# First weight products with the low parts last, one transfer of a half tile's maxima, and rewritten orders in a two-layer attention and mixture kernel

### What is the reference?

```python
x = x + attention_a(layernorm(x))   # w_qkv, b_qkv, w_dense, b_dense
x = x + ffn(layernorm(x))
x = x + attention_b(layernorm(x))   # Wq, Wk, Wv, Wo
x = x + ffn(layernorm(x))
```

### Which lines change?

Three things. (1) For tile 0 the two QKV halves go through `first_qkv`: per half of the chunks, hi x hi once the high parts are there (`chunk_hi`), then low activations x high weights; the products with the weights' low parts come last. 4 extra matmuls of `keep_warm` stand between the halves of QKV00 (5 before), `WARM_START` is 11 (15 before), `WARM_SECOND` 5 (7 before). (2) A half tile's maxima reach QT by one DMA whose destination is both rows, in place of two; the waits on `shift_ready` count 16 in place of 32. (3) All five orders are rewritten, with the same steps in them.

```diff
-WARM_START, WARM_SECOND, WARM_CHUNK, WARM_SCORES = 15, 7, 5, 2
+WARM_START, WARM_SECOND, WARM_CHUNK, WARM_SCORES = 11, 5, 4, 2
...
-                    for e in (0, 1):
-                        row, rows = SLOT * e + SHIFT, NJ // 2
-                        sp.dma_start(QT[row:row + 1, n % QRING, 2 * hf:2 * hf + 2, :].rearrange("r p c -> r (p c)").bitcast(F32),
-                                     minus_max[rows * e:rows * (e + 1), hf, :]).then_inc(shift_ready[half_index(n, hf)], 16)
+                    sp.dma_start(QT[SHIFT::SLOT, n % QRING, 2 * hf:2 * hf + 2, :].rearrange("r p c -> r (p c)").bitcast(F32),
+                                 minus_max[:, hf, :]).then_inc(shift_ready[half_index(n, hf)], 16)
...
-                    if unit in FIRST_PRODUCTS and k % 2 == 0:
-                        if unit == FIRST_PRODUCTS[0] and k:
-                            keep_warm(WARM_CHUNK, *zeros)
-                        wait_split(pe, 2 * unit[2] + k // 2)
...
+            def first_qkv(hf):
+                unit, x, first = ("QKV", 0, hf), tile_columns(0), hf * W_HALF
+                dst, cut = bank(unit)[:, 0:W_HALF], slice(first, first + W_HALF)
+                open_unit(unit)
+                wait_turned(("xT", 0))
+                for half in (0, 1):
+                    if (hf, half) == (0, 1):
+                        keep_warm(WARM_CHUNK, *zeros)
+                    pe.wait_ge(chunk_hi, 2 * hf + half + 1)
+                    pieces = (2 * half, 2 * half + 1)
+                    for k in pieces:
+                        nc.tensor.matmul(dst, xT_hi[:, k, x], w_hi[:, k, cut], start=(k == 0), stop=False)
+                    wait_low(("xT", 0))
+                    for k in pieces:
+                        nc.tensor.matmul(dst, xT_lo[:, k, x], w_hi[:, k, cut], start=False, stop=False)
+                for k in range(KT_HID):
+                    if k % 2 == 0:
+                        wait_split(pe, 2 * hf + k // 2)
+                    ins = nc.tensor.matmul(dst, xT_hi[:, k, x], w_lo[:, k, cut], start=False, stop=(k == KT_HID - 1))
+                close_unit(ins, unit)
```

More of the change, by code:

```diff
@@ L247 @@
     "tensor": spelled("tensor",
-        "cdcdddgwhghhhhhihghcjhjjijhdhcdgjhjjhkijdgjhjjhhkjhjhjjihgjhkhjjhkhjjhjjhjihjhoohdjjhhjjkjhjgjjhkhjjihjhkkjhjj"
-        "hjjhkjhojojhjjgjirkhjjhkkjjjhshjjjrjhjkkhjjhojhoujjjijsvJjjjkkjjrujjvjjsjCjjJjDjjjjkkkkCodoDuGvJdrgsCvuGJDghhh"
-        "ChdhhGDihdhGjjgjihhjhjjhkhjjhjkhjghjhjijhjhjjkkjjjhhjjjhjjhjjhjjkkkjjiojjojjjkjjjjkjjjkjjjrjjjkksoouvJrsvuJ"),
+        "cdcdgwhdhghdghhihhhchijjdhjcdgjhjhjhkjihjgdjhhjjkjhgjihkhjhjjhjhkhoojjhjhjjihjhjhkkhjjjhgjjhdjjhjhjjjijhhkkjhh"
+        "jjkhjjhojhjojjgjjjrihkkkhjjjhhjjrjsjjhjjhsjjjhjhujviJjokkkkjjjojuCjjjvjjJjjrDjsjjjjCkkkkudoodvJrGDsgCvuGJDhhhg"
+        "ChdDhiGhdhGhjgjhijhjhjhkhjjjhjjhjhkgjjjihhjjkkhjjjhjhjjhjjhjjhjjjojijjkkkjjjojjkjjjkjjjkjjjrjjkksoouvJrsvuJ"),
     "vector": spelled("vector",
-        "abIaIbcIIdcdefedfdahabhhehhfhhbhechfhdhecdhefhlfdhhhhhhlhhhhhhhhelhofdhhhephqhlhhhhhhfohlprhhqlhshhrhhthopqsJt"
-        "AlBrCJsDABlCtEFdoepqfDJAEBrdesFtCfJABhDhhEChFhhdDhEeFfhdehhhhfhhhhhlhhhhhlhhoplqrlsntopqrJstJ"),
+        "abcIaIbdeIIfcdaeahfdhbehfdhhhehhcfhbdhcdehhfhehlfdhhhlhhhhhlhohhhhehfhhlhdhhphhhhqhhehfolphqrhhhrshhtshhJlAtBo"
+        "pqlCJArBsCDEtldopqeFJAdrBfDseEtFCfJAhDBhhCEFhdhDEheFhfdhehhhfhhhhhlhhhhhhhhlolpqrlsntopqrJstJ"),
     "scalar": spelled("scalar",
-        "bIIcbIIcffgwgfibgcjfijIbjjcgjfjfijIjgIjjjjjjnijgjjjjjjnijjfjIjnjjjjjgjjfijjIjjjjjjjnqjjjgijrjjjqnjjjjjjjjrjnIs"
-        "jIjujjisjjjjjqjjjurjBIjjjCjjsjjDjnjjBCnFdDufqGdrBgFsCfuGDgBCFdGDiFfdGgijjjjjfjjjjIIgjjijjjjjnjjjjjjjjjjjjjinjj"
-        "jjjjjjjjjjjqjjjjjjnrnsuqrsu"),
+        "bcIIbIIcfgfgfgbiwcfIibjjcjgfjjjjifgjnjIjjjginjjjjjIjjjjijjjfjjgnjjjjjjjnijjIjjjjIjqjfjjjjgjijjrqIjjjnjrjjjsjjj"
+        "jjjujiIjInsjBjjjjujCjjjqjjrDjjBjsjnjCjdFnudqIrGfDBgsFCufGDBgCFdDiGFdfGgjijjjfjjjjjjjgjijjjjnIjjjjjjjjjjjjjijjj"
+        "njjjjjjjjnjjjqjjjjjrnsuqrsu"),
     "gpsimd": spelled("gpsimd",
-        "aaddadaeddIdIndIndpneIneIqpnqnIpAqIeIDAnndpqDAdADdDdInInpqnpq"),
+        "aaddaddaIddeedIennnedIpInpIqqnIAnIIpqADnndpqADdADIdDdnInpnqpq"),
     "sync": spelled("sync",
-        "iHHiHiHiiHiiHHiHJJJiHiHiiJJJ"),
+        "HiHiiHiHiiHHiHHJiJHiJJHiiiJJ"),
 }
@@ L808, in _ @@
                     if n:
-                        act.wait_ge(shift_ready[half_index(n - 1, hf)], 16 * 2)
+                        act.wait_ge(shift_ready[half_index(n - 1, hf)], 16)
                     drain(step, minus_max[:, at[1], :], bank(step)[0:NJ, 0:P], -1.0)
@@ L849, in _ @@
             uses_seen, turned_seen = [0] * WORK_BANKS, [0]
-            FIRST_PRODUCTS = [("QKV", 0, 0), ("QKV", 0, 1)]
             def open_unit(unit, needs=()):
@@ L926, in tile_columns @@
                 return slice(n % 2 * P, (n % 2 + 1) * P)
+            def first_qkv(hf):
[18 more added lines that the diff above has]
+                close_unit(ins, unit)
             def qkv(n, hf):
+                if n == 0:
+                    first_qkv(hf)
+                    return
                 x, w = (xT_hi, xT_lo), (w_hi, w_lo)
@@ L989, in score @@
                 if i == 0 and c == 0:
-                    pe.wait_ge(shift_ready[half_index(n, hf)], 16 * 2)
+                    pe.wait_ge(shift_ready[half_index(n, hf)], 16)
                 if s >= SCORE_BANKS:
```

### What did one profiled run look like?

The page is one execution under the profiler, slowest core; times in us unless marked ns, Lnnn a source line. Parts: engine busy times, 40 slices in busy tenths (PEclk is TensorE's granted clock), DMA queues, the critical chain, the costliest instruction groups (busy, mean ns, idle before and its releaser), DMA issues.

```text
span 221.4 us, 4045 instructions; the slowest of 8 cores (219.5 to 221.4 us)
## 1 busy us (share of the span) xinstructions
PE 210.4 (95%) x1331; PEld 149.4 (67%) x1331; DVE 164.3 (74%) x486; ACT 141.0 (64%) x299; POOL 82.0 (37%) x131
## 2 busy tenths in 40 slices
PE   6989989999999999999999999999999989999973
PEld 5769667875668645747685856998785655636961
DVE  2367887899999899899856346686968989362852
ACT  2552859588865796668757973576368868387120
POOL 3734370733540281924433922352120451103020
PEclk9999999999999999999999999999999999999997
DMA  5996005033002000031012000000023000000011
GB/s 113 239 254 139 7 6 189 0 104 99 3 3 73 1 1 3 0 99 49 0 19 79 3 24 0 3 25 0 0 53 118 26 4 0 15 14 0 0 47 47
DMA packets 7539, 10.30 MB, mean 47 GB/s; under 512 B 2176, under 2 KB 4304, under 8 KB 7520
## 3 DMA queue, kind: packets, MB, share of 16 engines
q1 hardware_dynamic: 7520, 10.06, 16.2%
HBM read 8.91 MB, written 0.52 MB: 43 GB/s over the span
## 4 chain that ended last, share of the span: by engine, by line
PE 72%; DVE 8%; ACT 5%; DMA 5%; POOL 4%; issue 2%; SPq 2%; ACTq 0%; DVEq 0%
PE scores L997 12%; PE work L967 11%; PE ctx_ps L1016 11%; PE work L913 9%; PE work L919 8%; PE work L915 8%; PE work L895 6%; PE scores L1002 4%; DMA probs<-in_w 4%; POOL w_lo L616 2%; DVE rowmax L1230 2%; POOL x_sb L566 1%; ACT QT L659 1%; DMA QT<-minus_max 1%; PE work L1097 1%
## 5 line engine op out<-in xcount | busy, mean ns | idle before, releaser
L768 ACT ACTIVATE probs<-scores 128x512 f32<-128x512 f32 (+1 forms) x128 | 66.2, 571 | 22.3 <-PE scores L997 13.8
L997 PE MATMUL scores<-QT,KT 128*128 128x512 f32 (+1 forms) x128 | 48.3, 434 | 0.6 <-DMA QT<-minus_max 0.6
L967 PE MATMUL work<-KT,QT 128*128 128x384 f32 (+11 forms) x144 | 44.2, 383 | 1.7 <-DVE rowmax L1230 0.8
L1226 DVE CUSTOM_DVE_ANT_0 work<-work,seen_sb 128x288 f32<-128x288 f32 (+7 forms) x64 | 34.8, 604 | 0.7 <-PE work L967 0.4
L967 PEld LDWEIGHTS work<-KT,QT 128*128 128x128 f32 x144 | 25.6, 190 | 13.7 <-issue 5.1
L997 PEld LDWEIGHTS scores<-QT,KT 128*128 128x128 f32 x128 | 23.5, 190 | 12.4 <-ACT probs L768 8.0
L1016 PE MATMUL ctx_ps<-probs,V 128*32 128x512 f32 (+1 forms) x256 | 30.1, 574 | 0.0
L557 POOL TENSOR_TENSOR rstd<-veps,neghalf 128x1 f32<-128x1 f32 x14 | 8.3, 595 | 40.4 <-DVE veps L1145 34.3
L580 POOL TENSOR_TENSOR rot<-qk,sin_sb 128x160 f32<-128x160 f32 (+1 forms) x24 | 12.6, 547 | 28.1 <-DVE qk L1169 18.9
L588 POOL TENSOR_TENSOR cT_lo<-ctx_turned,cT_hi 128x256 fp32r<-128x256 f32 x11 | 8.3, 755 | 38.0 <-ACT cT_hi L695 38.0
L1230 DVE TENSOR_REDUCE rowmax<-work 128x2 f32<-128x128 f32 (+7 forms) x48 | 19.8, 462 | 2.5 <-PE work L976 2.5
(11 more groups left out here) (132 smaller groups left out, 440.6 us busy)
## 6 DMA issues: line engine op xcount, KB each, us to landing
stage<-in_w SPq DMA_DIRECT2D x6, 384.0 KB, 4.3
stage<-in_wd SPq DMA_DIRECT2D x4, 512.0 KB, 3.6
stage<-in_wf SPq DMA_DIRECT2D x2, 536.0 KB, 4.0
x_sb<-in_x SPq DMA_DIRECT2D x4, 256.0 KB, 6.1
probs<-in_w SPq DMA_DIRECT2D x2, 384.0 KB, 8.3
x_own<-x_sb SPq DMA_DIRECT2D x4, 128.0 KB, 2.5
b_sb<-in_b SPq DMA_DIRECT2D x2, 192.0 KB, 8.5
QT<-minus_max SPq DMA_DIRECT2D x24, 4.0 KB
```

The source lines that it names most:

```text
L768: nc.scalar.activation(probs[:, s % RING, lo:hi], scores[:, s % SCORE_BANKS, lo:hi], ACT.Exp).then_inc(exp_done, 1)
L967: ins = nc.tensor.matmul(bank(unit)[:, 0:len(gs) * keys], QT[:, n % QRING, q, j * P:(j + 1) * P], KT[:, gs[0]:gs[-1] + 1, 0:keys], start=T ...
L997: ins = nc.tensor.matmul(scores[:, s % SCORE_BANKS, lo:hi], KT[:, g, i * P:(i + 1) * P], QT[:, n % QRING, g // 2, lo:hi], start=True, stop ...
L1226: drained(nc.vector.tensor_tensor_reduce(bank(unit)[:, 0:keys], bank(unit)[:, 0:keys], seen[:, BANK - keys:BANK], 1.0, MASKED, ALU.add, AL ...
```

### How fast was the old version?

| | us |
|---|---|
| runs of before: lowest, median, highest | 222.78, 223.62, 223.9 |
| the profiled execution's own time | 223.53 |
| span of its slowest core (3) | 221.4 |
| spans of the 8 cores | 219.5 to 221.4 |
| busy in the span: PE, DVE, ACT, POOL | 210.4, 164.3, 141.0, 82.0 |

### What happened to the run time?

Change in run time: -1.5%.

The changed kernel takes 220.06 us (median of 4 runs, 219.46 to 221.22), the kernel before 223.56 us beside it: ratio 0.985, interval 0.981 to 0.988. It is 3.5 us faster. The forecast was 222.0 us, in a range from 220.0 to 224.6: the direction is right, the time lies 0.06 us above the lower end of the range, and a gain of 1.5 us was forecast where 3.5 came.

What follows compares the result with a forecast made beforehand. PE was taken as the bound, with VectorE close behind between 40 and 80 us. Terms 0.2 + 0.77 + 0.5 + 0.4 + 0.25 = 2.1 won, less 0.6 of new waits, net 1.5: 223.5 to 222.0 us, range 220.0 to 224.6.

Steps and rivals of the forecast that it cites:

- First product, QKV00, QKV01, QT00, first nat: Tile 0's opening steps on PE: first product at 9.0 in place of 10.48, first nat at 20.3 in place of 24.70.
- The wait of 0.5 before QT00: PE at 17.45 us, after QKV01 closes, waits 0.5 us for the split, where before nothing waited.
- The start's worth: Tile 0's start by itself wins only 0.2 us; QKV01 closes 0.75 earlier, most of it taken by a wait.
- the wait among the nats: PE's wait of 0.77 us at 31.33 for a row maximum in tile 0 goes, as QKV10 and QKV11 become filler.
- The new waits that I put at 0.6: With VectorE at 96% between 40 and 80 us, moved steps make small new waits; one of 0.6 us counted against the gain.
- The rival that VectorE takes all of it back: Between 40 and 80 us the gains are spent again as waits for row maxima; 223.0 us, chance 0.27.
- The DMA: One DMA for two in moving the maxima: the scores' wait at 180.90 shrinks by 0.5 us; the other 11 are hidden.
- H10 and H11: GpSimd's last low weights of layer 2 go ahead of tile 2's second norm; the wait at 127.46 goes, 0.4 us.
- Orders elsewhere: Moved steps after the start: 0.4 us at 127.46 and 0.25 at 51.16; the end keeps the order that matters.
- the wait at 51.16: PE's wait of 0.49 us there: QT20 ahead of QKV30 and moved nats win half, 0.25 us.
- PV of tile 3 held back: Slower rival: PV300 and PV301 behind S3033 leave ScalarE without a buffer; 225.7 us, chance 0.09.
- The clock: Slower rival: PE thinly filled between 12.6 and 17.5 us, clock falls to 1.2 GHz, up to 3 us; 225.0, chance 0.06.

Runs made afterwards that it cites:

- e6_new_to_o11: Changed kernel with the new orders only up to the output product of tile 1 (about 85 us), then the orders of before; full-clock cores took 218.1 us.

### Why was the prediction right, and where it was too small?

**First product, QKV00, QKV01, QT00, first nat.** Forecast 9.0, 12.6, 17.45, 17.9, 20.3; measured 9.26, 12.65, 17.81, 17.75, 20.23. Two errors partly cancel: xn was ready 0.6 later on this core than I took it to be (6.97 against 6.41), and the transposes ran with the clock up (0.63, not 1.0). The wait of 0.5 before QT00, for the split to end at 17.9, isn't there: the split's last low slot was done by 17.61, and QKV01 closed 0.36 later than forecast, on two short waits for its low weights.

**The start's worth.** 0.2 at the start and 0.77 for the wait among the nats, 1.0 together; the lead at 34 us is 0.7 to 1.0 on five of the eight cores. That was right as a sum; how it splits is not shown, as the run that was to tell missed its aim. Set directly against the kernel with the old start and the same later orders, the changed kernel gives 0.2 us of it back between 45 and 55 us, on each core, and later nothing that all cores show. The new waits that I put at 0.6 are there too, 0.76 of them at 151 to 158 us, but they come with the new orders and not with the new start. The rival that VectorE takes all of it back falls: VectorE is as full as before, and from 85 us on PE is ahead of its old self on every core. In small it came true once, as the 0.75 for a row maximum on core 7.

**The DMA.** Forecast 0.5. In the old orders 0.66 on cores 1 and 3 and 0 on the other six, and I had read it on core 3; in the new ones 1.0 at full clock. The single DMA lands in time and its issue takes 0.51, less than either bound of mine.

**H10 and H11.** Forecast 0.4, measured 0.35 to 0.40.

**Orders elsewhere: the step that failed in size.** I had 0.25 for the wait at 51.16 and nothing else from 34 us on, beyond the two terms above, and set 0.6 of new waits against them: 0.55 in all. Core 3 won 4.0 there (lead 1.00 to 4.99); with what the DMA measured in the new orders (1.1 on this core) and H10/H11 (0.35) taken off, 2.5 are left where I had 0.25, less 0.6. I took "PE busy 19.88 of 20" for "no room", and it was not: the profile models a matmul's end past the start of the next (a 128x256 one is 0.28 long where the next starts 0.12 behind it), so short gaps don't show as idle and long ones show shorter. I worked it out afterwards from the starts of core 3's matmuls: the distance to the next start, less the columns at 2.4 GHz, less what the quickest fifth of that kind of pair takes. Between 36 and 204 us of the kernel before, 184 distances (blocks of PV apart) are over 0.05 us too long, 23.1 us together; in the same work of the kernel after 175, 19.8 us: 3.3 us less. (With the pairs grouped in other ways it is 1.7 to 3.0 us less, so the size is rough and the sign is not.) Six of the old ones are over 0.3 (2.8 us together, at 50.2, 126.8, 146.0, 154.1, 174.9 and 180.0; the first is 0.72, where the timeline has 0.49), four or five of the new ones (1.4 to 2.0 us). The rest, 1.0 to 2.4 us by the grouping, is in gaps that no list shows. Part of the rest is the blocks of PV, below. Which of the many moved steps closes which gap was not tried one by one, apart from H10/H11.

**PV of tile 3 held back.** It doesn't decide: the lead grows from 85 to 123 us, and the blocks of PV grow to 24 and 32 matmuls without a wait behind them.

**The clock.** I gave it 0.06 and looked for it in one profile, where it isn't: no core shows 0.50 before 20 us in the profiled run. In the other runs it is there: on 5 of 32 cores, which end 1.3 us later in the median and up to 2.9, and since the slowest of eight sets the time it takes 1 us from the gain: the longest span of a run is on the average 1.9 us above the full-clock median, and 0.9 before. Where traces show it with this start it begins at 16 to 21 us, behind the stretch from 12.6 to 17.5 in which I looked for it, and costs a core 1.6 to 5.2 us in e6_new_to_o11, where I had put up to 3. My evidence against it (a gapped stretch from 210 to 218 us at full clock) said nothing about the start, as the runs with old orders show.

**Luck in the range.** At full clock the change wins 4.1 us, which from 223.5 is 219.4, below the range. The measured time lies within it because a clock that I had given a chance of 0.06 takes back 1 us of the orders' gain, which I had put at too little: two errors against each other.

### What carries over to other kernels?

A busy share of 99% on an engine whose ends are modelled leaves room that no list of waits shows; compare the starts of its instructions with what they stream before calling it full. Judge a start, and a term read from one core, by all cores of several runs: a clock that falls on one core in six sets the time of most runs of eight, and the wait for the DMA stood on two cores of eight. The runs speak for filling the place where PE stands idle, and not the places that already have filler. And when orders of several engines are changed together, test them by cutting the run in time and read the lead along it, as each cut has a seam with a cost of its own.

### What did the runs show of the hardware?

A block of PV (matmuls with weights of 128 by 32) has a price of its own beside that of its matmuls. Timeline of core 3, kernel after:

```profile
52.00 1.07 PE L1032 MATMUL ctx_ps<-probs,V 128*32 128x512 f32 x8
...
68.21 1.93 PE L1032 MATMUL ctx_ps<-probs,V 128*32 128x512 f32 x16
...
93.51 2.78 PE L1032 MATMUL ctx_ps<-probs,V 128*32 128x512 f32 x24
```

From the start of a block to the start of what follows it is 1.00 us for 8, 1.85 for 16, 2.71 for 24 and 3.57 for 32, in both kernels: 0.86 for each 8 and 0.14 once. The kernel before has 21 blocks between 33 and 204 us, the kernel after 18, so by an estimate from these numbers (3 times 0.14) 0.4 us of the gain is merging them. The issue of one DMA of 16 partitions into two rows took 0.50 to 0.65 us, no more than one of 8 partitions into one row (0.63 to 1.39).
